# Edge-sum turns, norm and gate of a mixture layer run as one pipeline of tiles, and its slot table built in single-pass products

**Profile.** How to read it: one execution, slowest core, us unless ns; L and a number is a source line. 1 busy time by engine, 2 the same in 40 slices (tenths; PEclk the granted TensorE clock), 3 DMA queues, 4 the chain that set the end, 5 groups by cost and what they waited for, 6 DMA issues and landing times. The chain is left out here.

```text
span 2716.0 us, 46306 instructions
## 1 busy us (share of the span) xinstructions
PE 2448.3 (90%) x16076; PEld 2260.7 (83%) x16076; DVE 1757.8 (65%) x4289; ACT 1337.9 (49%) x2870; POOL 1208.9 (45%) x1327
## 2 busy tenths in 40 slices
PE   7888999899989998997997799967779899999998
PEld 6778998899988998996666788855669799998998
DVE  6566877677767776764667623236777677777565
ACT  4334556466645654554551122233225366665687
POOL 1323444245525551565871032245777377776000
PEclk9889999999999999998996599976989699999799
DMA  5211112111111111124322354535766066776011
GB/s 113 70 39 40 39 41 78 32 40 44 47 60 43 43 44 50 46 59 96 88 84 74 102 168 146 143 109 170 200 197 178 29 203 205 218 218 179 24 36 31
DMA packets 150282, 259.73 MB, mean 96 GB/s; under 512 B 35713, under 2 KB 95884, under 8 KB 149926
## 3 DMA queue, kind: packets, MB, share of 16 engines
q0 software_dynamic: 49632, 145.61, 19.9%
q1 hardware_dynamic: 100422, 111.17, 13.7%
HBM read 219.88 MB, written 36.82 MB: 95 GB/s over the span
## 5 line engine op out<-in xcount | busy, mean ns | idle before, releaser
L961 POOL DMA_INDIRECT gat<-table,srcT x400 | 415.5, 1039 | 351.9 <-DVE m L2793 225.1
L1107 POOL DMA_INDIRECT x_rows<-table,srcT x392 | 401.9, 1025 | 185.9 <-issue 123.0
L617 PE MATMUL pa<-w,act 128*125 128x256 f32 x2400 | 358.9, 288 | 13.1 <-DVE act L2552 12.9
L617 PE MATMUL pb<-hT,w 128*128 128x378 f32 (+1 forms) x1920 | 336.6, 311 | 2.6 <-ACT gf L1969 1.6
L617 PEld LDWEIGHTS pa<-w,act 128*125 128x125 f32 x2400 | 314.2, 187 | 18.0 <-DVE act L2552 17.9
L617 PEld LDWEIGHTS pb<-hT,w 128*128 128x128 f32 x1920 | 287.1, 190 | 4.9 <-ACT gf L1969 2.0
L2251 ACT ACTIVATE gf<-pb,bne 128x378 f32<-128x378 f32 (+1 forms) x320 | 194.2, 607 | 153.9 <-PE pb L617 141.6
L2552 DVE TENSOR_TENSOR act<-gf,act 128x378 fp32r<-128x378 f32 (+1 forms) x320 | 153.6, 483 | 107.6 <-ACT act L1972 105.7
L1969 ACT ACTIVATE gf<-pb,b1s 128x378 f32<-128x378 f32 (+1 forms) x320 | 165.9, 518 | 107.8 <-PE pb L617 97.0
L1073 POOL DMA_INDIRECT xtok<-table,tabi x64 | 61.0, 954 | 261.3 <-PE pt L1607 137.0
L2184 ACT ACTIVATE hid<-pb,b1u 128x256 f32<-128x256 f32 x128 | 60.7, 474 | 218.3 <-PE pb L1618 218.3
(11 more groups left out here) (517 smaller groups left out, 5622.5 us busy)
## 6 DMA issues: line engine op xcount, KB each, us to landing
e<-in_L_ffn_W_dram SPq DMA_DIRECT2D x40, 512.0 KB, 4.6
spill<-m SPq DMA_DIRECT2D x80, 170.0 KB, 2.0
msg<-spill SPq DMA_DIRECT2D x40, 340.0 KB, 2.9
yslots<-yo SPq DMA_DIRECT2D x64, 128.0 KB, 2.2
fraw<-in_L_ffn_W_dram SPq DMA_DIRECT2D x32, 256.0 KB
w1r<-in_L_mix_W_dram SPq DMA_DIRECT2D x7, 1024.0 KB, 5.0
gat<-table,srcT POOLq DMA_INDIRECT x400
x_rows<-table,srcT POOLq DMA_INDIRECT x392, 3.7
```

Source lines behind the costliest of these rows:

```text
L617: mm = nc.tensor.matmul(ps, lhs(l), rhs(r), start=first and n == 0, stop=last and n == 2)
L961: pool.indirect_dma_start(out=gat[:, i % 2, c, :], out_offset=None, in_=table0, in_offset=bass.IndirectOffsetOnAxis(ap=srcT[:, i * GC + c: ...
L1107: pool.indirect_dma_start(out=x_rows[:, n % UB, c, :].bitcast(F32), out_offset=None, in_=table1, in_offset=bass.IndirectOffsetOnAxis(ap=sr ...
```

**Old kernel.**

| what | value |
|---|---|
| median of 3 runs | 2715.19 us (2711.66 to 2715.43) |
| profiled execution, its span | 2717.73 us, 2716.0 us |
| TensorE busy over the span | 90% |
| turn sums, 1447 to 1474 us: PE / DVE busy, granted clock | 23.34 / 24.90 of 27 us, 0.51 |
| gate, 1474 to 1511 us: PE / DVE / ACT busy, granted clock | 28.20 / 21.57 / 11.35 of 37 us, 0.50 |
| slot table, 1527 to 1553 us: PE / DVE busy, granted clock | 21.84 / 21.76 of 26 us, 0.50 |
| first turn of sums; first turn of gate rows; last mask's start | 1445.25; 1482.74; 1544.25 us |
| `tabi` written on VectorE | 1552.84 us, for 0.22 us |

**Task.**

```python
# per row of the first layer, x: 3125 x 256
x = x + gnn(xn) + mix(xn)               # gnn: 4 heads, sums of messages / (sum of exp + 1e-10)
xf = layernorm(x)                       # (x - m) / sqrt(v + 1e-5), no scale
logits = xf @ gate_w + gate_b           # 256 -> 8
probs = softmax(logits)
top2_vals, top2_idx = top_k(probs, 2)
# for its two experts: y = gelu(xf @ W1[e] + b1[e]) @ W2[e] + b2[e], weighted and added
```

**Change tried.** The barrier between the turns and the gate goes. TensorE's loop over 33 + 1 turns now holds the transposes of sums of tile n, the transposes of gate rows of tile n - 8 and the logits of tile n - 9. In this loop GpSimd adds the edge sums to `z`, and takes the power -1/2 of the variance and the scaled mean; VectorE takes the statistics of tile n - 2; ScalarE writes the normalised rows and copies the turned ones. The gate weights are loaded a stage earlier. For the slot table the masks are fp32r, the product with the row numbers goes from VectorE to ScalarE, and the masks have two buffers of their own in place of borrowed rows. The table is read out before the biases of the units are gathered, which were gathered ahead of it.

```diff
+TURN_LAG = 8
-    ohb = sb("ohb", [P, 2, GT, P], F32, s6m)
-    oha = sb("oha", [TP, 2, 2, GT, 2 * NUN], F32, s6m)
+    ohb = sb("ohb", [P, 2, 2, GT, P], R32, s6m)
+    oha = sb("oha", [TP, 2, 2, GT, 2 * NUN], R32, s6m)
...
 # gpsimd
-        stage_end(pool, 4)
+        for n in range(NT + 3):
+            if n < NT:
+                pool.wait_ge(s["g_used"], n + 1)
+                nc.gpsimd.tensor_tensor(z[:, n, :], z[:, n, :], gout[:, n % 2, :], ALU.add).then_inc(s["z_add"], 1)
+            if n >= 3:
+                t = n - 3
+                pool.wait_ge(s["z_ve"], past["z_ve"] + 2 * (t + 1))
+                me.link(pool, nc.gpsimd.tensor_tensor(rs6[:, 2, t:t + 1], rs6[:, 0, t:t + 1], mhalf[:, 0:1], ALU.pow))
+                me.join(pool)
+                nc.gpsimd.tensor_tensor(rs6[:, 3, t:t + 1], rs6[:, 1, t:t + 1], rs6[:, 2, t:t + 1], ALU.mult).then_inc(s["z_nr"], 1)
...
 # tensor
-        turn_tile(0)
-        for n in range(NT):
-            if n + 1 < NT:
-                turn_tile(n + 1)
-            tile_logits(n)
+        for n in range(NT + TURN_LAG + 1):
+            if n < NT:
+                turn_sums(n)
+            if 0 <= n - TURN_LAG < NT:
+                turn_tile(n - TURN_LAG)
+            if n > TURN_LAG:
+                tile_logits(n - TURN_LAG - 1)
...
         for g in range(NG):
-            pe.wait_ge(s["dve_go"], 9 + RR + g)
+            pe.wait_ge(s["hot_w"], past["hot_w"] + (g + 1) * GT)
...
 # scalar
+        for n in range(NT + 1):
+            if n < NT:
+                act.wait_ge(s["z_nr"], past["z_nr"] + n + 1)
...
+                nc.scalar.activation(gate_rows(n // GT)[:, n % GT, :], z[:, n, :], ACT.Identity, bias=rs6[:, 3, n:n + 1],
+                                     scale=rs6[:, 2, n:n + 1]).then_inc(s["hn_ready"], 1)
+            if n:
+                act.wait_ge(s["t_ps"], GT + T_MOE + n)
+                if n >= 3:
+                    act.wait_ge(s["y_ps"], Y_MOE + n - 2)
+                nc.scalar.activation(hn_T(n - 1)[:, :, 0:TP], pt[:, (n - 1) % 2, 0:H * P].rearrange("p (h c) -> p h c", h=H)[:, :, 0:TP],
...
+        for g in range(NG):
+            act.wait_ge(s["dve_go"], 9 + RR + g)
+            for j in range(GT):
+                nc.scalar.mul(oha[:, g % 2, :, j, :], oha[:, g % 2, :, j, :].bitcast(F32), idf[:, g * GT + j:g * GT + j + 1]).then_inc(s["hot_w"], 1)
...
 # vector
+        inverted = invert(0, sums(0))
+        for n in range(NT + 2):
+            if n + 1 < NT:
+                summed = sums(n + 1)
+            if n >= 2:
+                t = n - 2
+                dve.wait_ge(s["z_add"], past["z_add"] + t + 1)
+                me(nc.vector.bn_stats(st6[:, t % GT, :], zt(t)))
+                spread = me.value
+            if n < NT:
+                dve.wait_ge(me.sem, inverted)
+                nc.vector.tensor_tensor(gout[:, n % 2, :].rearrange("p (h f) -> p h f", h=MH), by_feature(n)[:, 0:MH, 0:MF],
+                                        den[:, n % 2, 1, :].unsqueeze(2).to_broadcast([TP, MH, MF]), ALU.mult).then_inc(s["g_used"], 1)
+            if n + 1 < NT:
+                inverted = invert(n + 1, summed)
+            if n >= 2:
+                dve.wait_ge(me.sem, spread)
+                me(nc.vector.bn_aggr(mv6[:, t, :], st6[:, t % GT, :]))
+                me.join(dve)
+                nc.vector.tensor_scalar(rs6[:, 0, t:t + 1], mv6[:, t, 1:2], EPS, None, ALU.add).then_inc(s["z_ve"], 1)
+                nc.vector.tensor_scalar(rs6[:, 1, t:t + 1], mv6[:, t, 0:1], -1.0, None, ALU.mult).then_inc(s["z_ve"], 1)
+            if n >= GT + 6 and n % GT == 1:
+                gate_logits6(n // GT - 2)
...
-            nc.vector.tensor_tensor(oha[:, g % 2], oha[:, g % 2],
-                                    idf[:, tiles].unsqueeze(1).unsqueeze(3).to_broadcast(hot_a), ALU.mult).then_inc(s["dve_go"], 1)
+            me.join(dve)
+            nc.vector.tensor_tensor(oha[:, g % 2], iota[0:TP, 0:2 * NUN].unsqueeze(1).unsqueeze(1).to_broadcast(hot_a),
+                                    slot_of[0][:, :, tiles].unsqueeze(3).to_broadcast(hot_a), ALU.is_equal).then_inc(s["dve_go"], 1)
```

**Forecast.** From 1445 to 1553 us a chain without overlap was taken to bound the kernel: TensorE's turns, a 12 us hole, gate work, slot products. Pipeline 7 us plus slot table 7 us gave 14 us off, 2701 us, range 2689 to 2709.

**Outcome.** New time over old: 0.9943, so faster.

The changed kernel takes 2703.8 us (median of 8 runs, 2696.87 to 2708.2) against 2715.31 us before (8 runs, 2710.89 to 2721.09). The ratio is 0.9943, 95% interval 0.9931 to 0.9955: 15.5 us off, 12.2 to 18.7. The profiled execution took 2696.87 us; its span is 2695.1 us.

The account below looks back on a forecast made before the run.

Parts of the forecast that it names:

- TensorE's work and its clock: Turns to last logits: 25 us of sums plus 29.6 us of gate turns and logits, about 55 us at clock 0.50.
- The way to the other side: Merged turns: VectorE, GpSimd and ScalarE do not overlap, over 3.2 us a turn, about 2724 us; slower had chance 0.03.
- GpSimd's pace in the first eight turns: Turns holding only sums: GpSimd needs about 1.7 us a turn against 1.05 us on TensorE, adding 5 us.
- the pipeline was put at 7 us: Turns and gate in one loop: the 12 us hole goes, the loop ends at 1505 us, 7 us gained.
- The slot table: Slot table: 3 us a group plus a 4 us tail, about 18 us in place of 24.8, 7 us gained.
- The bias gather behind the table: After the slot table: 4.3 us on VectorE, fitting nearly into the wait for the first gather.
- the experts run unchanged: Experts behind the slot table: should run unchanged, with no gain or loss counted.
- The sum of 14 us: Whole kernel: 7 us from the pipeline and 7 us from the slot table, giving 2701 us.

**Why the prediction was right, and which of its steps were wrong.**

**The main cause.** Before the change TensorE paused once for 12.3 us between the turns of edge sums and the turns of gate rows, while VectorE's last sums and a barrier (2.2 us), the load of the gate weights (3.9 us) and the first statistics and norm (6.1 us) passed. From the first turn to the last logits the kernel before took 67.10 us, 12.3 of them in this pause. The pipeline takes 54.93 us. It shortens nothing that TensorE does; it closes the pause. With the pipeline alone, and the old slot table, the stretch took 55.57 us and the kernel was 10.3 us faster (5.7 to 14.7) of the 15.5 us (12.2 to 18.7; 11.5 by the medians) that the whole change gives. With the new slot table alone it was 5.2 us faster (1.4 to 9.0).

**TensorE's work and its clock: right.** The prediction summed 25 us of sums and 29.6 us of gate work to 55 us at a clock of 0.50. The loop took 54.93 us, and 54.34 us in a second trace. The way to the other side that it named, a turn of over 3.2 us because the helpers do not overlap, did not come: a mixed turn takes 2.21 us. (25 turns at 1 us more would have given 2726 us by its own sum, not 2724.) The changed kernel by stretches (length, PE, PEld, DVE, ACT, POOL busy, granted clock, DMA share, GB/s):

```profile
1432.00:1437.00 5.00, 5.00 (x25) 3.22 (x24) 2.69 (x7) 1.20 (x6) 2.63 (x9) 1.00 0.07 26
...
1440.00:1442.00 2.00, 1.91 (x15) 1.91 (x15) 0.94 (x7) 0.00 (x0) 0.00 (x0) 0.84 0.12 39
...
1450.00:1484.80 34.80, 34.80 (x176) 34.80 (x176) 20.34 (x132) 14.39 (x34) 23.57 (x51) 0.50 0.35 102
```

The clock is 1.0 in the wide products of the edge stage, falls in the first 2 us of the small transposes, which follow a pause of 2.1 us, and stays at 0.50 through 34.80 us in which TensorE is busy without a gap. So here the pause, filled with such work, did not bring the clock back; the gain is the pause alone.

**GpSimd's pace in the first eight turns: wrong.** This step added 5 us: at about 1.7 us a tile GpSimd was to hold back TensorE's 1.05 us as long as turns hold only sums. That is why the pipeline was put at 7 us where it gave 12.2. GpSimd does take 1.5 us a tile, but TensorE turned the first nine tiles in 9.20 us. Two tiles went at the higher clock, 0.6 us each; from the fifth on a turn started every 1.19 us, which is VectorE's pace (busy 5.83 of 6.00 us, 1444 to 1450 us). The three buffers in which TensorE leaves its sums and the two behind VectorE take up GpSimd's backlog of so few tiles: its addition came 2.1 us after the turn's start in the first tile and 5.3 us in the ninth, and the mixed turns of 2.21 us then let it catch up to 4.5 us by the twelfth. With all 25 turns of sums ahead of the gate rows, TensorE did turn every 1.51 us behind VectorE's buffers, the stretch took 61.97 us, and only 7.6 us of the whole gain were left (2.4 to 12.8). Even there TensorE turned twelve tiles in 13.1 us before the pauses of 0.2 us in each turn began. The step used a rate where a backlog was to be counted: half a microsecond a tile over eight tiles, against the depth of the buffers.

**The slot table: right in its mechanism, its gain put 1.5 us too large.** It was put at about 18 us in place of 24.8, with VectorE, ScalarE and TensorE in a round over two buffers. The terms named for it, five groups of 3 us and 4 us behind them, add up to 19 us, so most of the miss is in the addition. It took 19.33 us in three of the four traces with this order, 19.32 in the fourth. A round of two groups is 6.39 us, 3.2 us a group where 3 was estimated. Single-pass products halve TensorE's time for a group (4.47 us before, 2.36 us after), and then most of the round is VectorE's masks (2.3 us) and ScalarE's products (1.6 us).

**The bias gather behind the table: wrong.** It was to fit nearly into the wait for the first gathered rows. It takes 4.4 us, but register loads of 2.5 us stand behind it in VectorE's queue, which the sum had left out. The first copy of gathered rows came 7.20 us after the table in place of 5.91. With the gather alone put back to its old place the copy came after 5.95 us again, and the table 0.8 us later, so that 0.5 us net is what this order costs in waits.

**The half clock behind the table: its fall is not the change's.** The prediction had the experts run unchanged. In the first pair of traces they started slower, with products at 0.50, and the first output came 19.61 us after the table in place of 15.60. The same fall shows in a second trace of the unchanged kernel (17.22 us), with the pipeline alone (17.24) and with the gather put back (17.11). The first trace of the kernel before is the only one of eight without it. The stretch is longer where the gather is behind the table (18.48 to 19.82 us; means of two traces each, 19.05 us for the change and 16.41 before). In one of these four traces it is 18.48 us, which is the 17.1 to 17.2 us of the falls with the gather ahead plus the wait of 1.3 us. In the other three the clock is also back at 1.0 later, 13.6 to 14.2 us after the table, against 12.2 us in that one and 10.0 to 10.3 us with the gather ahead. Whether the order causes this later rise is left open: timed, the kernel with the gather put back (0.9931, interval 0.991 to 0.9951) can't be told from the changed one (0.9943).

The sum of 14 us came close to the measured gain by luck, since errors offset each other. By the means of two traces each the pipeline gave 12.5 us (7 forecast) and the table 5.5 us (7 forecast), and 2.6 us were given back behind the table (about none forecast): 15.4 us. Timed it is 15.5 us by the ratio and 11.5 us by the medians.

**What to carry to other kernels.**

A merged pipeline is worth the idle time it closes on the engine that paces it: read that pause as one line of the waits, and expect the sum of that engine's work to stay. A slower helper engine need not cost anything in a short lead-in, if its backlog there fits into the buffers and the main turns are longer than its own (here nine tiles, and 2.21 us against 1.51). Work moved behind a hand-over is not free because a wait is there: count everything that stands in the same queue, register loads too.

**What the runs showed of the hardware that was not expected.**

Whether TensorE's clock holds through the short pauses behind the table differs from one execution to the next: 1.0 throughout in one trace of the kernel before (pauses of 0.6 and 0.8 us), 0.52 and 0.63 for 4 us in the other (1.0 and 0.8 us). The Trainium skill, "TensorE: Matmul & The Clock Gate", section "What's actually happening", says that at its start the same kernel shows different counts of slow products from run to run; the two traces show the like behind a pause in the middle of a kernel.

Work without a gap need not bring the clock back: in the kernel before the 100 instructions of slot products ran back to back for 21.6 us at 0.50. It rose to 1.0 at 1556.8 us, during the 24 products of 128x128 that follow them (1552.5 to 1557.5 us).

An fp32r product of the slot table is one instruction, and it takes about as long as one of the two instructions of an fp32 product: 2.36 us for 10 instructions after the change, 4.47 us for 20 before, 0.24 and 0.22 us each, all at a clock of 0.50.
